# Attention stage of a three-part decoder layer: fewer maxima subtracted by TensorE, residuals ahead of the scores, values of four groups in turn

### Which function is being tuned?

```python
x = x + stp(layernorm(x))
q, k = rope(layernorm(x) @ Wq.T), rope(ctx @ Wk.T)
v = ctx @ Wv.T
s = where(pad & causal, q @ k.T / sqrt(8), -inf)      # per head
x = x + softmax(s) @ v @ Wo.T + bo
h = layernorm(x)
x = x + (shared(h) + sum(w[e] * expert[e](h) for the top 2 of 8)) / 3
# expert: (silu(h @ W1) * (h @ W3)) @ W2
```

### What does the change do?

TensorE subtracts the maxima of pieces 0 and 1 (tile 0), VectorE those of 2, 3 and 4; before, TensorE had 0, 3 and 4. The two residual products are issued ahead of each tile's scores, into columns 256 to 383 of banks that also hold scores, and the values of pieces 0 and 1, and of 3 and 4, become one loop each in which the groups alternate innermost. Two of the experts' low parts are made ahead of the softmax, with the high parts ahead of the masked keys. A guard on wholly masked rows (`poison`) moves from VectorE to ScalarE.

```diff
-PE_SHIFTS = (0, 3, 4)
+PE_SHIFTS = (0, 1)
-HIGH_EARLY, HIGH_MIDDLE, HIGH_LATE = 1, 5, 7
-LOW_EARLY, LOW_MIDDLE, LOW_FOLDED, LOW_NORM, LOW_POOL = 1, 2, 3, 5, 6
+HIGH_EARLY, HIGH_MIDDLE, HIGH_LATE = 2, 5, 7
+LOW_EARLY, LOW_FOLDED, LOW_NORM, LOW_POOL = 2, 3, 5, 6
...
-        y_bank = [bank[1][:, 0:128], bank[5][:, 0:128]]
+        y_bank = [bank[1][:, 384:512], bank[5][:, 384:512]]
-        cross_bank = [bank[3][:, 0:D], bank[2][:, 0:D]]
+        cross_bank = [bank[1][:, 256:256 + D], bank[5][:, 256:256 + D]]
...
# GpSimd
-            low_weights(range(LOW_EARLY, LOW_MIDDLE))
...
-            pool.wait_ge(inv_widened, 1)
-            low_weights(range(LOW_MIDDLE, LOW_FOLDED))
+            pool.wait_ge(inv_widened, NT)
+            low_weights(range(LOW_EARLY, LOW_FOLDED))
...
# ScalarE
-            act.wait_ge(k_rot, 1)
-            for h in range(SIDES * PAIRS):
-                act.activation(km[:, :, h, :], by_batch(k_rope[:, :]), ACT.Copy, scale=head_mask[:, h:h + 1]).then_inc(km_done, 1)
...
             high_weights(range(HIGH_EARLY))
+            act.wait_ge(k_rot, 1)
+            for h in range(SIDES * PAIRS):
+                act.activation(km[:, :, h, :], by_batch(k_rope[:, :]), ACT.Copy, scale=head_mask[:, h:h + 1]).then_inc(km_done, 1)
...
+            act.wait_ge(most_done, 1)
+            act.activation(poison[:, :], masked_most[:, :], ACT.Copy, scale=OVERFLOW).then_inc(poison_ready, 1)
+            act.wait_ge(poison_ready, 1)
+            act.activation(poison_eps[:, :], poison[:, :], ACT.Copy, scale=0.0, bias=EPS * HD).then_inc(poison_eps_ready, 1)
             high_weights(range(HIGH_EARLY, HIGH_MIDDLE))
...
# TensorE
-            def values(n):
-                j, g0, g1 = PIECES[n]
-                wait_copied(n)
+            def values(pieces):
+                for n in pieces:
+                    wait_copied(n)
+                j, g0, g1 = PIECES[pieces[0]][0], PIECES[pieces[0]][1], PIECES[pieces[-1]][2]
                 for b in range(PER_TILE):
                     at = PER_TILE * j + b
                     for e in range(SIDES):
                         for g in range(g0, g1):
...
-            score(0, ((0, 1), (2, 3)))
+            cross_residual(0)
+            score(0)
...
+            cross_residual(1)
             pe.wait_ge(stat_done[1], NT)
...
-            score(1, ((0, 1), (2, 3)))
+            score(1)
             shift(0)
+            shift(1)
             turn_probs(0)
             turn_probs(1)
-            shift(3)
-            shift(4)
-            pe.wait_ge(biased_done, NT)
-            cross_residual(0)
             turn_probs(2)
-            values(0)
-            values(1)
+            values((0, 1))
             turn_probs(3)
             turn_probs(4)
-            values(2)
+            values((2,))
             spread_inv(0)
-            values(3)
-            values(4)
-            cross_residual(1)
+            values((3, 4))
             spread_inv(1)
...
# VectorE
             row_max(0)
+            row_max(1)
             norm_var(1, 1)
-            row_max(1)
+            row_max(2)
             scale_var(1)
-            shift(1)
-            row_max(2)
-            shift(2)
-            row_max(3)
-            row_max(4)
+            for n in DVE_SHIFTS:
+                if n > 2:
+                    row_max(n)
+                shift(n)
```

More of the change, by code:

```diff
@@ L196, in build @@
         scores = [halves[j][:, :, 0:PER_GROUP * SEQ].rearrange("q g (c m) -> q g c m", c=PER_GROUP) for j in range(NT)]
-        xn_bank = [[bank[0][:, 0:128], bank[5][:, 0:128]], None, [bank[4][:, 0:128], bank[5][:, 0:128]]]
+        xn_bank = [[bank[0][:, 0:128], bank[5][:, 0:128]], None, [bank[4][:, 0:128], bank[2][:, 0:128]]]
         v_bank = [bank[2][:, 0:128], bank[0][:, 128:256]]
@@ L515, in raw_values @@
             def raw_values(j):
-                act.wait_ge(av_mm, LAST_PIECE[j] + 1)
+                act.wait_ge(av_mm, (1, 3)[j])
                 act.activation(y_raw[:, tile(j)], y_bank[j], ACT.Copy).then_inc(y_raw_done, 1)
@@ L677, in _, with score @@
                 score_bias_under(g)
-            def score(j, pairs):
+            def score(j):
                 if j == 0:
@@ L682, in score @@
                 pe.wait_ge(q_rot, j + 1)
-                for pair in pairs:
+                for pair in ((0, 1), (2, 3)):
                     for b in range(PER_TILE):
@@ L726, in values @@
                             m = mm(y_bank[j][32 * g:32 * g + 32, SEQ * b:SEQ * b + SEQ], vblk[:, at, e, g].rearrange("q e p d -> q (e p d)"),
-                                   probsT[:, j, g, e, SEQ * b:SEQ * b + SEQ], start=(e == 0 and b == 0), stop=(e == SIDES - 1), skip_group_check=True)
+                                   probsT[:, j, g, e, SEQ * b:SEQ * b + SEQ], start=False, stop=(e == SIDES - 1), skip_group_check=True)
                 m.then_inc(av_mm, 1)
@@ L738, in cross_residual @@
             def cross_residual(t):
[L740 to L743, removed]
+                pe.wait_ge(biased_done, t + 1)
+                mm(cross_bank[t], x1_biased[:, tile(t)], ident, start=False, stop=False, skip_group_check=True)
             def cross_out(t):
@@ L963, in _ @@
             dve.tensor_reduce(masked_most[:, :], bias_bank, AX.X, ALU.max).then_inc(most_done, 1)
[L964 to L967, removed]
             for t in range(NT):
```

### What did one profiled run look like?

One profiled execution on the slowest core, in us unless ns is written; L12 is line 12 of the kernel. 1 busy time (PEld: TensorE's weight loads), 2 busy tenths in 40 slices (PEclk: granted clock), 3 DMA queues, 4 the chain that ended last, 5 costly groups with the idle time before them and its releaser, 6 DMA issues.

```text
span 58.7 us, 1273 instructions; the slowest of 8 cores (58.0 to 58.7 us)
## 1 busy us (share of the span) xinstructions
PE 52.2 (89%) x450; PEld 42.4 (72%) x450; DVE 42.4 (72%) x119; ACT 28.0 (48%) x68; POOL 26.1 (44%) x40
## 2 busy tenths in 40 slices
PE   4998699899967999499999689999999999999930
PEld 1332587789956845288786159999999999999920
DVE  0955369999999699993976752499997966844850
ACT  0470342499994970899589754404214124043000
POOL 5607590078968004999850996970080000000000
PEclk9999999999999999999999999999999999999999
DMA  0689799989999810000000000000000000000002
GB/s 0 174 213 144 204 275 319 307 270 303 310 306 352 306 69 6 0 0 0 17 0 0 0 0 0 0 0 11 0 0 0 0 0 0 0 0 0 0 21 68
DMA packets 1896, 5.39 MB, mean 92 GB/s; under 512 B 355, under 2 KB 1123, under 8 KB 1763
## 3 DMA queue, kind: packets, MB, share of 16 engines
q1 hardware_dynamic: 1597, 5.05, 29.9%
q10 hardware_dynamic: 294, 0.28, 1.7%
HBM read 5.20 MB, written 0.13 MB: 91 GB/s over the span
## 4 chain that ended last, share of the span: by engine, by line
PE 62%; DVE 14%; DMA 9%; issue 6%; POOL 2%; ACT 2%; SPq 1%; DVEq 0%; ACTq 0%
PE banks L789 23%; PE banks L850 14%; DMA kv<-in_kv 9%; DVE banks L922 5%; PE banks L708 4%; PE banks L726 4%; DVE state L930 4%; PE banks L699 4%; PE banks L689 2%; PE banks L573 2%; PE banks L670 2%; PE banks L646 2%; PE banks L612 2%; POOL prod L395 1%; ACT probs L508 1%
## 5 line engine op out<-in xcount | busy, mean ns | idle before, releaser
L546 ACT ACTIVATE silu<-banks 128x512 f32<-128x512 f32 x9 | 5.4, 598 | 14.0 <-PE banks L789 14.0
L789 PE MATMUL banks<-x_hi,w_in_hi 128*128 128x256 f32 x36 | 10.9, 303 | 0.0
L789 PE MATMUL banks<-x_hi,w_in_lo 128*128 128x256 f32 x36 | 10.1, 281 | 0.0
L789 PE MATMUL banks<-x_lo,w_in_hi 128*128 128x256 f32 x36 | 10.0, 282 | 0.0
L1088 DVE TENSOR_TENSOR hid<-banks,silu 128x512 f32<-128x512 f32 (+1 forms) x10 | 6.3, 635 | 5.0 <-ACT silu L546 3.7
L850 PE MATMUL banks<-w,hid 128*128 128x128 f32 x72 | 9.4, 275 | 0.0
L389 POOL TENSOR_TENSOR w_in_lo<-w_in,w_in_hi 128x512 fp32r<-128x512 f32 x6 | 7.6, 1271 | 3.6 <-DVE weight L1134 3.2
L850 PEld LDWEIGHTS banks<-w,hid 128*128 128x128 f32 x72 | 8.8, 191 | 0.0
L789 PEld LDWEIGHTS banks<-x_hi,w_in_hi 128*128 128x128 f32 x36 | 6.8, 189 | 0.1
L789 PEld LDWEIGHTS banks<-x_hi,w_in_lo 128*128 128x128 f32 x36 | 6.8, 190 | 0.0
L789 PEld LDWEIGHTS banks<-x_lo,w_in_hi 128*128 128x128 f32 x36 | 6.7, 188 | 0.0
(11 more groups left out here) (138 smaller groups left out, 98.4 us busy)
## 6 DMA issues: line engine op xcount, KB each, us to landing
w_in<-in_w_in SPq DMA_DIRECT2D x3, 768.0 KB, 10.4
w<-in_w SPq DMA_DIRECT2D x1, 1152.0 KB, 14.4
outp<-in_outp SPq DMA_DIRECT2D x1, 704.0 KB, 6.9
kv<-in_kv SPq DMA_DIRECT2D x1, 256.0 KB, 5.4
cross<-in_cross SPq DMA_DIRECT2D x1, 224.0 KB, 7.1
wqkv<-in_wqkv ACTq DMA_DIRECT2D x1, 192.0 KB, 5.5
x<-in_x SPq DMA_DIRECT2D x1, 128.0 KB, 2.8
out<-x SPq DMA_DIRECT2D x2, 64.0 KB, 1.6
```

What stands on the lines that cost most here:

```text
L546: act.activation(silu[:, e % 2], h1_bank[e % 2].rearrange("q (f n) -> q f n", f=FCH), ACT.Silu).then_inc(silu_done, 1)
L789: return mm(dst[:, TOK * f:TOK * f + TOK], w[:, e, which, 128 * f:128 * f + 128], x_part[:, :], start=start, stop=stop, skip_group_check=True)
```

### How long did it take before?

| what | value |
|---|---|
| median of 3 runs | 60.99 us (60.6 to 65.02) |
| profiled execution, its own time | 60.69 us |
| its span, slowest core | 58.7 us (cores 58.0 to 58.7) |
| busy: PE / DVE / ACT / POOL | 89% / 72% / 48% / 44% |
| chain that ended last, by engine | PE 62%, DVE 14%, DMA 9%, issue 6% |
| mean granted TensorE clock, this core | 1.000 |

### Faster or slower?

Change in run time: -1.6%.

| | before | after |
|---|---|---|
| median, us | 60.89 (4 runs) | 59.84 (4 runs, 59.71 to 59.91) |
| span of the slowest core in the profiled execution, us | 58.7 | 58.0 |
| own time of the profiled execution, us | 60.69 | 59.71 |

The ratio is 0.9842 with a 95% interval of 0.9813 to 0.987: faster by about 1.6%. One of the four times before is disturbed (65.02) and left out of the ratio; the median of the other three is 60.78. In later runs the kernel before took 60.76 us and the changed kernel 59.73, a ratio of 0.982 [0.9781, 0.9859].

A forecast was written before the change was run, and what follows sets the result against it. The prediction took TensorE's own list to bound the softmax stretch: about 2.2 us removed, 1.10 and about 0.4 added, net -0.7, with 0.3 given back, so -0.4 us. It forecast 60.4 us, between 59.6 and 61.3.

The forecast's parts named there:

- That TensorE's list bounds the stretch: From the turn of piece 0 to the last spread of the row sums, waits were to stay on TensorE, its list bounding.
- The order of the values, 0.25 us for pieces 3 and 4: Value products of pieces 3 and 4: 16 products in 0.57 us alternating instead of 0.82, saving 0.25 us.
- Half of 0.83, 0.4 us, for pieces 0 and 1: Value products of pieces 0 and 1: 32 over two groups take 0.83 us; four groups estimated at half, saving 0.4 us.
- The late residual, 0.42 us: Late residual product taken off TensorE's list, claimed to save 0.42 us.
- Maxima of piece 1 added for 1.10 us, those of 3 and 4 removed for 0.94: Subtractions of the maxima on TensorE: piece 1 adds 1.10 us, pieces 3 and 4 come off for 0.94 us.
- Early residuals, 0.4 us added: Two residuals ahead of the scores on TensorE, adding about 0.4 us and pushing the first subtraction back.
- 0.3 us given back by the exponentials and by the weight conversions ahead of the second copy: TensorE waiting for piece 2 behind delayed exponentials, and conversions perhaps holding the second value copy: 0.3 us for both.
- That the low parts lie off the chain: Experts' low parts and the guard were claimed to lie off the chain; no cost or gain was counted for them.
- The sum, -0.4 us: Whole change: net -0.7 us on TensorE less 0.3 us given back, leaving -0.4 us.
- the -0.7 counted on TensorE's list alone: TensorE's list: about 2.2 us removed against 1.10 us of maxima and about 0.4 us of residuals added, net -0.7 us.

### Why the forecast came out on the right side and fell short in size

The stage here is the stretch from the first product of the query projection to the last division (the product of the values with the reciprocal row sums); its front ends where the first value product starts. Pieces 0 and 1 of the softmax are the two halves of the first tile, piece 2 is half of the second, 3 and 4 are the rest.

The main cause of the measured gain is the order of the value products. With the loops of pieces 0 and 1, and of 3 and 4, merged so that the groups alternate, the two loops take 0.58 and 0.57 us instead of 0.83 and 0.82; that order alone in the kernel before saved 0.42 us of the stage (60.39 us against 60.76), and taken back in the changed kernel it cost 0.50 us (60.28). In the changed kernel, where the scale of the second tile's queries comes 0.6 us later than before, this gain is kept because two low parts of the experts' weights on GpSimd have moved, the second ahead of the softmax and the third behind the row sums: with both put back, and the guard on wholly masked rows on VectorE again, the whole gain was gone, 60.82 us.

The stage of the changed kernel is 0.71 us shorter than before, 0.2 us more than the order of the values gives. This rest is there with either of two moves alone: with the maxima as before and the residuals early, and with the residuals late and the maxima exchanged, the stage was within 0.03 us of the changed kernel's. No run took both back.

- **That TensorE's list bounds the stretch: right for its second half, not for the first.** After the first values the chain is TensorE's without a gap. Ahead of them TensorE waits for ScalarE's exponentials, 0.84 us before and 0.65 us (0.21 and 0.44) in the changed kernel, and the front is 8.43 us against 8.42.
- **The order of the values, 0.25 us for pieces 3 and 4: right** (0.82 to 0.57). **Half of 0.83, 0.4 us, for pieces 0 and 1: too much**; 0.25 was measured. The step that failed halved a fixed part along with the products. From 16 products in 0.82 us with one group, 16 in 0.57 and 32 in 0.83 with two, and 32 in 0.58 with four, an estimate that takes the entry into the loop as the same in all four is 0.31 us for it and 32, 16 and 8 ns per product: the pace doubles with the groups, the entry does not shrink. The Trainium skill, page "TensorEngine Tiling (Array Packing)", section "Tiling Modes", says that different tiles can load weights and multiply in parallel; the trace agrees with it by these paces.
- **The late residual, 0.42 us: about twice too much.** Gone, it saved 0.23 us, because the product that follows the values pays for the change whichever it is: the spread of the row sums took 0.24 us behind the residual and 0.43 directly behind the values. The same section of the Trainium skill says that changing the tiling mode drains TensorE; these two durations agree with it.
- **Maxima of piece 1 added for 1.10 us, those of 3 and 4 removed for 0.94: the addition was counted where it cost nothing.** Eight subtractions take 1.95 us where four took 1.12, so the second four cost 0.83, and they fall into the 0.84 us in which TensorE had only waited for the first exponential. The gain from this is used up by the new waits ahead of the later turns: with the exchange alone put back the stage was the same to 0.01 us (60.02 us).
- **Early residuals, 0.4 us added: right in kind.** They delay the first subtraction by 0.3 us; with both late again the front was 0.25 us shorter and the late part 0.22 longer, 59.98 us in all. In the changed kernel the exponentials then hold the front, so exchange and early residuals take from each other: with the residuals late and the maxima as before the front was 8.42 us, with the maxima exchanged as well 8.18.
- **0.3 us given back by the exponentials and by the weight conversions ahead of the second copy: too little for the first, nothing for the second.** TensorE waits 0.65 us for the exponentials of pieces 1 and 2, and its three turns take 0.66 us each where they took 1.27 for two and 0.44, about 0.9 us together; the front came out even only because the 0.84 us ahead of the first turn were filled. The second copy of the values began at 30.12 us, right behind the last value product of the chain at 30.07, and the division waited for the spread of the row sums, not for the copy.
- **That the low parts lie off the chain: wrong, and the largest miss.** Put back together with the guard they cost 0.88 us of the stage. The second low part, 1.27 us, then stands on GpSimd between the query scale and the first fold and puts the last widening of the row sums off by 0.84 us. The third runs beside that widening, which takes 0.59 us instead of 0.23; it ends at 30.98 us, and TensorE waits for it. In the kernel before, with the same low parts in those places, the last widening still ended in time (at 30.25 us, its spread began at 31.00), because the scale started 0.6 us sooner and TensorE arrived later. That the guard and the order of the masked keys have no share, and how much falls to which low part, is read from the trace alone; none was put back by itself.
- **The sum, -0.4 us:** the stage gave -0.71. That this is near the -0.7 counted on TensorE's list alone is luck. What comes off was counted 0.34 us too high (0.15 for the values of pieces 0 and 1, 0.19 for the late residual), the 1.10 us of added subtractions cost nothing on the chain, and the waits and turns took 0.9 us where 0.3 had been set aside. The forecast of 60.4 us starts from about 60.8, without saying so; from there the stage alone would have given 60.1.
- **What stays open:** some 0.3 us of the measured gain lies outside the recorded span, 1.7 us instead of 2.0. It came with the changed kernel and with the values put back in it, and was absent when the maxima, the residuals or the low parts went back. No run shows what it is.

### What carries over to other kernels?

Where small products use a quarter of the array, let the groups alternate innermost and count the entry into such a loop apart from its products: only the products shrink. When the list of the bounding engine gets shorter, look up when each of its waits would have been satisfied: the row sums had just under half a microsecond in hand here (with the value order alone, which takes 0.50 us off the list, 0.06 us were already lost to them), the later query scale took more, and with the low parts in their old places nothing was gained. Work added to the list costs nothing where it fills a wait: here 0.83 us of subtractions fell into 0.84 us of waiting. Moving work ahead of a stage pays only if what it delays is not what ends that stage; with the residuals 0.25 us went on at one end and 0.22 came off at the other.

### What did the runs show of the hardware that was not expected?

The price of a full-width product depends on its neighbour: the same spread of the row sums, two instructions, took 0.24 us behind another full-width product and 0.42 to 0.43 us behind the narrow value products. Some small VectorE operations took longer while GpSimd ran. The copy of 128x128 that widens the row sums took 0.59 us beside a low part and 0.23 us with GpSimd idle, and where it lay on the chain this cost 0.36 us. In the changed kernel with the low parts and the guard put back, a 128x2 operation took 1.12 us while GpSimd ran a low part, and the other small one after it 0.17:

```profile
17.83 1.26 POOL L389 TENSOR_TENSOR w_in_lo<-w_in,w_in_hi 128x512 fp32r<-128x512 f32 x1 [0.21 <-ACT w_in_hi L482]
18.00 1.12 DVE L958 TENSOR_SCALAR poison<-masked_most 128x2 f32<-128x2 f32 x1
...
19.15 0.17 DVE L960 TENSOR_SCALAR poison_eps<-poison 128x2 f32<-128x2 f32 x1
```

The long one ended with GpSimd's instruction, at 19.1 us; it cost nothing here, as VectorE then sat idle 0.46 us more until the projection was done. That the one held up the other is read from these times; no run tests it alone.
